# Weights handed over transposed, split from SBUF, and a mean of absolute values by a reduction and a product with ones

## The diff under test

kernel() hands over the four matrices and the weight transposed. The transposes of matrices and signs on TensorE go, with their banks and waits. ScalarE and VectorE split straight from the loaded tile in SBUF; VectorE writes the signs straight to half_sign. The absolute values are summed over the four blocks by one VectorE reduction, then over partitions by a product with ones, and ScalarE scales the sum into alpha2; four ScalarE activations and two DMAs go. `warm` no longer waits for ct_lo.

```diff
             def prep_hi(w, blocks=range(KD)):
+                act.wait_ge(s_nat[w], 16)
                 for k in blocks:
-                    n = prep_no[w, k]
-                    act.wait_ge(s_prep_ps, n + 1)
                     at = (w * KD + k) * D
-                    a.activation(ct_hi[:, at:at + D], prep_banks[n][:], ACT.Copy).then_inc(s_prep_hi, 1)
+                    a.activation(ct_hi[:, at:at + D], nat[:, w, k], ACT.Copy).then_inc(s_prep_hi, 1)
...
                 if fixed(i) and i == SIGNS:
-                    for k in range(KD):
-                        act.wait_ge(s_sign_ps, k + 1)
-                        a.activation(half_sign[:, k], sign_banks[k][:].bitcast(f16)[:, 0:D], ACT.Copy)\
-                         .then_inc(s_sign, 1)
+                    act.wait_ge(s_alpha_ps, 1)
+                    a.activation(alpha2[:], ps_alpha[:], ACT.Copy, scale=2.0 / D).then_inc(s_alpha, 1)
...
-                if fixed(i) and i in (1, 2):
-
-                    act.wait_ge(s_nat[WEIGHT], 16)
-                    for b in (FIRST_HALF, SECOND_HALF)[i - 1]:
-
-                        a.activation(silu[:], nat[:, WEIGHT, b], ACT.Abs, scale=2.0 / D,
-                                     accum_out=row_abs[:, b:b + 1]).then_inc(s_row_abs, 1)
-                        act.wait_ge(s_row_abs, b + 1)
...
-                    v.tensor_tensor(ct_lo[:, at:at + D], prep_banks[n][:], ct_hi[:, at:at + D].bitcast(f32),
+                    v.tensor_tensor(ct_lo[:, at:at + D], nat[:, w, k], ct_hi[:, at:at + D].bitcast(f32),
                                     ALU.subtract).then_inc(s_prep_lo, 1)
...
                     for b in range(KD):
-                        v.tensor_scalar(sign16[:, b], nat[:, WEIGHT, b], 0.0, -0.5, ALU.is_ge, ALU.add)\
-                         .then_inc(s_sign16, 1)
-                    dve.wait_ge(s_ident, 1)
-                    v.tensor_copy(ident16[:], ident[:]).then_inc(s_sign16, 1)
+                        v.tensor_scalar(half_sign[:, b], nat[:, WEIGHT, b], 0.0, -0.5, ALU.is_ge, ALU.add)\
+                         .then_inc(s_sign, 1)
+                    v.tensor_reduce(abs_sum[:], nat[:, WEIGHT].rearrange("p b o -> p o b"), AX.X, ALU.add,
+                                    apply_absolute_value=True).then_inc(s_abs_sum, 1)
...
-            def prep(w, blocks=range(KD)):
-                pe.wait_ge(s_nat[w], 16)
-                for k in blocks:
-                    n = prep_no[w, k]
-                    at_least(pe, s_prep_lo, prep_out(n, prep_banks[n]))
-                    transpose(prep_banks[n], lambda b: nat[:, w, b, k * P:(k + 1) * P]).then_inc(s_prep_ps, 1)
 
             def warm(times):
                 pe.wait_ge(s_prep_hi, 1)
-                pe.wait_ge(s_prep_lo, 2)
                 for _ in range(times):
-                    t.matmul(ps_prep[1][:], ct_hi[:, 0:P], ct_hi[:, 0:D], start=True, stop=True)
+                    t.matmul(ps_warm[:], ct_hi[:, 0:P], ct_hi[:, 0:D], start=True, stop=True)
...
-                if fixed(i) and i in PREPS:
-                    prep(PREPS[i])
                 if fixed(i) and i == SIGNS:
-                    pe.wait_ge(s_sign16, KD + 1)
-                    pe.wait_ge(s_prep_lo, len(prep_order))
-                    for k in range(KD):
-                        transpose(sign_banks[k][:].bitcast(f16), lambda b: sign16[:, b, k * P:(k + 1) * P], ident16)\
-                            .then_inc(s_sign_ps, 1)
+                    pe.wait_ge(s_abs_sum, 1)
+                    t.matmul(ps_alpha[:], ones[:], abs_sum[:], start=True, stop=True).then_inc(s_alpha_ps, 1)
...
             pe.wait_ge(s_ident, 1)
-            prep(0, range(1))
...
             last.then_inc(s_slot_ps, 1)
-            prep(0, range(1, KD))
-            prep(1)
-
-
             warm(8)
             transpose1(0)
             warm(7)
...
-             "ctx_w": np.ascontiguousarray(ctx_2048), "weight": np.ascontiguousarray(L0_ffn_weight),
+             "ctx_w": np.ascontiguousarray(np.transpose(ctx_2048, (0, 2, 1))),
+             "weight": np.ascontiguousarray(np.transpose(L0_ffn_weight)),
```

More of the change, by code:

```diff
@@ L59, in xattn_ffn @@
         ps_h2T, ps_m = bank("ps_h2T"), bank("ps_m")
-        ps_prep = [bank("ps_prep0"), bank("ps_prep1")]
+        ps_alpha, ps_warm = bank("ps_alpha"), bank("ps_warm")
         ps_rank, ps_chunk_sum, ps_first, ps_slot = ps_y[:, 0:E * NC], ps_m[:, 0:1], ps_h2T[:, 0:E + 1], ps_hT[:, 0:NT]
@@ L67, in xattn_ffn @@
         ct_lo = sb("ct_lo", [P, E * KD * D], f32r)
-        sign16 = sb("sign16", [P, KD, D], f16)
         half_sign = sb("half_sign", [P, KD, D], f32r)
@@ L71, in xattn_ffn @@
         bias_bc = sb("bias_bc", [P, D])
-        row_abs = sb("row_abs", [P, KD])
-        alpha_dram = nc.dram_tensor("alpha_dram", (D,), f32).ap()
-        ident, ident16 = sb("ident", [P, P]), sb("ident16", [P, P], f16)
+        abs_sum = sb("abs_sum", [P, D])
+        ident = sb("ident", [P, P])
         ones = sb("ones", [P, P])
@@ L159, in xattn_ffn @@
         s_ident, s_filled, s_masks, s_iotas = sem("s_ident"), sem("s_filled"), sem("s_masks"), sem("s_iotas")
-        s_prep_ps, s_prep_hi, s_prep_lo = sem("s_prep_ps"), sem("s_prep_hi"), sem("s_prep_lo")
-        s_row_abs, s_alpha_dram, s_alpha = sem("s_row_abs"), sem("s_alpha_dram"), sem("s_alpha")
-        s_sign16, s_sign_ps, s_sign = sem("s_sign16"), sem("s_sign_ps"), sem("s_sign")
+        s_prep_hi, s_prep_lo = sem("s_prep_hi"), sem("s_prep_lo")
+        s_abs_sum, s_alpha_ps, s_alpha = sem("s_abs_sum"), sem("s_alpha_ps"), sem("s_alpha")
+        s_sign = sem("s_sign")
         s_lane_off, s_lane_hot, s_table = sem("s_lane_off"), sem("s_lane_hot"), sem("s_table")
@@ L185, in xattn_ffn @@
         prep_no = {wk: n for n, wk in enumerate(prep_order)}
[L187 to L192, removed]
         def tile_of(buf, j):
@@ L237, in _ @@
             sp.dma_start(bias_bc[:], bias.partition_broadcast(P)).then_inc(s_bias, 16)
[L238 to L242, removed]
         @block.gpsimd
@@ L623, in scale @@
                 if fixed(j) and j == 0:
-                    dve.wait_ge(s_alpha, 16)
+                    dve.wait_ge(s_alpha, 1)
                 at_least(dve, s_m, j + 1)
@@ L722, in _, with transpose @@
             t.matmul(ps_first, chunk_sum[:], expert_before[:], start=True, stop=True).then_inc(s_rank_ps, 1)
-            def transpose(ps, src, identity=ident):
+            def transpose(ps, src):
                 for b in range(KD):
-                    last = t.transpose(ps[:, b * P:(b + 1) * P], src(b), identity[:])
+                    last = t.transpose(ps[:, b * P:(b + 1) * P], src(b), ident[:])
                 return last
-            def prep(w, blocks=range(KD)):
-                pe.wait_ge(s_nat[w], 16)
-                for k in blocks:
-                    n = prep_no[w, k]
-                    at_least(pe, s_prep_lo, prep_out(n, prep_banks[n]))
-                    transpose(prep_banks[n], lambda b: nat[:, w, b, k * P:(k + 1) * P]).then_inc(s_prep_ps, 1)
             def warm(times):
                 pe.wait_ge(s_prep_hi, 1)
-                pe.wait_ge(s_prep_lo, 2)
                 for _ in range(times):
-                    t.matmul(ps_prep[1][:], ct_hi[:, 0:P], ct_hi[:, 0:D], start=True, stop=True)
+                    t.matmul(ps_warm[:], ct_hi[:, 0:P], ct_hi[:, 0:D], start=True, stop=True)
             def transpose1(j):
```

## The computation

```python
def _L0_xattn_ref(hidden_states, token_ids, Wg, Wu, Wd):
    ...
    for e in range(E):
        g = jax.nn.silu(jnp.einsum('bsd,fd->bsf', hidden_states, Wg[e]))
        u = jnp.einsum('bsd,fd->bsf', hidden_states, Wu[e])
        y = jnp.einsum('bsf,df->bsd', g * u, Wd[e])
        out = jnp.where((expert_ids == e)[..., None], y, out)
...
    alpha = jnp.mean(jnp.abs(w), axis=tuple(range(1, w.ndim)), keepdims=True)
    bw = jnp.where(w >= 0, 1.0, -1.0) * alpha
...
x = x + _L0_xattn_ref(_layernorm(x, axis=-1), itok_BxS_13_99985, ctx_2048, ctx_2048, ctx_2048)
x = x + _L0_ffn_ref(_layernorm(x, axis=-1), L0_ffn_weight, L0_ffn_bias)
```

## Baseline

| what | value |
|---|---|
| median of 3 runs | 200.76 us (200.69 to 202.25) |
| profiled execution: span | 198.9 us |
| TensorE busy | 178.1 us (90%) |
| VectorE busy | 121.1 us (61%) |
| ScalarE busy | 82.6 us (42%) |
| GpSimd busy | 117.4 us (59%) |
| TensorE waits for ps_h2T's source h (ScalarE, line 408) | 3.4 us in 8 waits |
| TensorE waits for the first matrix's DMA | 2.8 us, once |
| TensorE waits for ct_lo ahead of `warm` | 1.6 us, once |

### Profiler output for the unedited kernel

The page is one execution under the profiler, slowest core; times in us unless marked ns, Lnnn a source line. Parts: engine busy times, 40 slices in busy tenths (PEclk is TensorE's granted clock), DMA queues, the critical chain, the costliest instruction groups (busy, mean ns, idle before and its releaser), DMA issues.

```text
span 198.9 us, 3852 instructions
## 1 busy us (share of the span) xinstructions
PE 178.1 (90%) x923; PEld 144.4 (73%) x924; DVE 121.1 (61%) x257; ACT 82.6 (42%) x145; POOL 117.4 (59%) x217
## 2 busy tenths in 40 slices
PE   0669999999999989999999999999999999999740
PEld 0567988888888867787878787878778787887430
DVE  4976889663755656565666556464656555555860
ACT  3664576393442536344342424252525334141400
POOL 3766676752062667566667675766757577554650
PEclk9999999999999999999999999999999999999996
DMA  5759983540200010101010100101010101101021
GB/s 146 278 129 350 391 280 120 161 109 0 53 2 3 0 53 3 53 0 53 2 53 0 53 12 40 53 0 53 0 53 0 53 3 54 53 0 56 2 105 53
DMA packets 6173, 14.32 MB, mean 72 GB/s; under 512 B 1296, under 2 KB 1296, under 8 KB 6160
## 3 DMA queue, kind: packets, MB, share of 16 engines
q0 software_dynamic: 2560, 8.39, 12.3%
q1 hardware_dynamic: 3600, 5.78, 8.6%
HBM read 9.97 MB, written 4.20 MB: 71 GB/s over the span
## 4 chain that ended last, share of the span: by engine, by line
POOL 26%; issue 20%; PE 12%; ACT 5%; DVE 4%; POOLq 2%; DVEq 0%; ACTq 0%
POOL rs L281 7%; POOL out_rows L314 6%; POOL out_rows_dram L321 5%; ACT h L408 5%; POOL var L278 3%; POOL nm L296 2%; PE ps_y L760 1%; PE ps_y L758 1%; PE ps_y L759 1%; POOL rs_in L288 1%; PE ps_m L789 1%; PE ps_z L760 1%; PE ps_z L759 1%; PE ps_z L758 1%; PE ps_m L790 1%
## 5 line engine op out<-in xcount | busy, mean ns | idle before, releaser
L408 ACT ACTIVATE h<-xs,nm,rs 128x512 f32<-128x512 f32 (+1 forms) x16 | 13.0, 814 | 51.2 <-POOL nm L296 51.2
L758 PE MATMUL ps_z<-ct_hi,hT_hi 128*128 x76 | 30.6, 402 | 0.0
L760 PE MATMUL ps_z<-ct_hi,hT_lo 128*128 x76 | 30.1, 396 | 0.0
L758 PE MATMUL ps_y<-ct_hi,gT_hi 128*128 x72 | 30.0, 417 | 0.0
L759 PE MATMUL ps_z<-ct_lo,hT_hi 128*128 x76 | 30.0, 394 | 0.0
L388 ACT ACTIVATE h<-xs,nm,rs_in 128x512 f32 x19 | 15.6, 820 | 31.3 <-POOL nm L291 31.2
L760 PE MATMUL ps_y<-ct_hi,gT_lo 128*128 x72 | 28.5, 396 | 0.0
L759 PE MATMUL ps_y<-ct_lo,gT_hi 128*128 x72 | 28.4, 394 | 0.0
L304 POOL TENSOR_TENSOR xs<-xs,bias_bc 128x512 f32 (+1 forms) x14 | 18.1, 1291 | 15.9 <-ACT h L408 14.9
L789 PE MATMUL ps_m<-half_sign,h2T_hi 128*128 128x512 f32 x60 | 25.0, 416 | 1.4 <-DVE h2T_lo L600 1.4
L633 DVE TENSOR_TENSOR gu<-ps_z,silu 128x512 f32<-128x512 f32 x19 | 13.1, 692 | 20.3 <-ACT silu L394 20.3
(11 more groups left out here) (166 smaller groups left out, 347.0 us busy)
## 6 DMA issues: line engine op xcount, KB each, us to landing
nat<-in_ctx_w SPq DMA_DIRECT2D x4, 1024.0 KB, 7.5
nat<-in_weight SPq DMA_DIRECT2D x1, 1024.0 KB, 13.4
xs<-in_x,token_of POOLq DMA_INDIRECT x16, 3.8
bias_bc<-in_bias SPq DMA_DIRECT2D x1, 256.0 KB, 12.7
alpha<-alpha_dram SPq DMA_DIRECT2D x1, 256.0 KB, 3.3
out_rows_dram<-out_rows,out_idx POOLq DMA_INDIRECT x14, 2.8
tid<-in_token_ids SPq DMA_DIRECT2D x1, 8.0 KB, 1.6
alpha_dram<-row_abs SPq DMA_DIRECT2D x1, 2.0 KB, 9.8
```

The source lines that it names most:

```text
L408: a.activation(h2[:], tile_of(xs, j), ACT.Identity, bias=nm2[:], scale=rs2[:]).then_inc(s_h2, 1)
L758: t.matmul(ps[:], hi[:, blk], c_hi, start=(k == 0), stop=False)
L760: last = t.matmul(ps[:], lo[:, blk], c_hi, start=False, stop=(k == KD - 1))
```

## Measured

The kernel now needs 1.8% more time.

The changed kernel took 204.51 us (median of 4 runs, 204.44 to 204.85), against 200.73 us before (median of 4): 3.78 us slower, ratio 1.0181 with a 95% interval of 1.0146 to 1.0216. The profiled execution's span is 202.4 us against 198.9.

The account below looks back on a forecast made before the run. TensorE was taken to set the pace from about 19 until past 70 us, then GpSimd's chain, fed by TensorE. A late start of +1.7 us less a gain of 1.0 made +0.7: 201.4 us, range 199.4 to 203.0.

Parts of the forecast that it names:

- a late start at half rate: Start: TensorE idles until h arrives, likelier than not falls to half rate; transpose and seven dummies take about 1.7 us longer.
- a gain of 1.0 us up to the ps_y product of item 2: What is left of the 1.3 us gain after the reduction delays gT_lo of item 2: about 1.0 us.
- the strided reduction of absolute values: VectorE, behind the sign operations' place: 2,048 elements, an estimated 2.3 us, delaying gT_lo of item 2.
- four unchanged subtractions for each matrix: VectorE keeps its work: the first ps_y product's gT_lo stays behind four unchanged subtractions, so most of the naive gain is lost.
- h of item 0: Start: after the first eight dummies at about 8.5 to 12, TensorE idles until h arrives at 16.8.
- The gain up to the first ps_y product: That product began at 29.33, its gT_lo was ready at 27.93: gain so far 1.3 us.
- TensorE set the pace: TensorE has no gap from about 19 to past 70 us; behind that GpSimd's chain paces the loop, fed by TensorE.
- The naive 3.5 us of lost transposes: TensorE: two sets of sixteen transposes, about 1.7 us each, and 0.9 of sign transposes removed, 0.9 product added: 3.5 us.
- The f32 product with ones of 512 columns: TensorE: one added f32 product of 512 columns, an estimated 0.9 us.

## Looking back

### Why the prediction was wrong

The prediction was 201.4 us in a range of 199.4 to 203.0, within 1% as the likeliest; the kernel took 204.51, 1.8% more than before. It added 1.7 us for a late start at half rate to a gain of 1.0 us up to the ps_y product of item 2, which made 0.7 us slower there. Measured, that product began 3.34 us later: the first product was 2.40 late, and nothing was gained behind it but 0.94 lost.

**The main cause.** The change takes 4.0 us of busy time from TensorE, and pays for it with three delays in the first 47 us. One is the strided reduction of absolute values on VectorE: 3.81 us long, ahead of gT_lo, which TensorE needs. With a copy of 512 elements in its place, which leaves out the mean, the kernel took 202.78 us, 1.73 less. The other two are TensorE's half rate at the start, and VectorE's splits with both operands in SBUF, which hold up GpSimd. With these two taken away as well (26 dummy products instead of 8, and a PSUM bank of zeros as the first operand, which leaves out the lo parts) it took 199.80 us, 2.98 less again, and 0.84 under the kernel before (200.64). So the three delays together cost 4.71 us, more than the loss of 3.78, and 0.84 us is what the rest of the change gains without them. The splits were not put right alone in the changed kernel, so their share by themselves is not shown.

**The half rate at the start was right, but not its weight in the sum.** The prediction thought it likelier than not that TensorE, idle after its dummy products, would fall back to half rate, and that the transpose of h and the seven dummies behind it would take 1.7 us longer. They took 1.74 longer by their starts: 0.77 against 0.41 us, and 3.13 against 1.75. The granted clock, by stretches of the changed kernel (us, busy time of PE, PEld, DVE, ACT, POOL, then the granted clock, DMA share, GB/s):

```profile
14.00:16.00 2.00, 0.00 (x0) 0.00 (x0) 2.00 (x4) 0.00 (x0) 1.53 (x3) 0.81 0.80 226
...
18.20:21.30 3.10, 3.10 (x9) 2.47 (x8) 2.08 (x4) 1.41 (x2) 2.24 (x5) 0.50 1.02 363
...
22.20:24.50 2.30, 2.30 (x12) 1.80 (x11) 0.90 (x3) 0.00 (x0) 1.75 (x3) 1.00 1.02 358
```

TensorE did nothing from about 12.2 to 17.4, the granted clock fell to 0.50 (1.2 GHz) within that time, stayed there through the dummies and was back at 1.00 (2.4 GHz) by 22.2. The Trainium skill's page "TensorE: Matmul & The Clock Gate", section "What's actually happening", says the same: the gate goes to half rate after idleness and opens after sustained work; this trace agrees, with 0.50 behind 5.3 us of idle time. Ahead of this fall the record reads 1.00 from the start, but the eight dummies at 8.57 took 3.58 us, against 2.08 in the kernel before, so they ran at half rate already, and the record cannot be relied on there.

The half rate also reached into the first two products, so that the first item's twelve ended 2.66 us late (the next transpose of h at 24.48 against 21.82). With the wait on ct_lo put back ahead of the dummies, and still no transposes, the first eight ran at half rate (3.42 us) but right in front of h; the seven behind it took 1.86 us, and the first product began 1.41 us earlier (203.91 us in all). So it was the idle time, more than the missing transposes themselves, that cost the start. With 26 dummies instead of 8 no fall was recorded, the seven dummies took 1.86 us, and the first product began 1.8 us earlier, yet the time fell by only 0.44 us, which is within the spread of the runs. The prediction added this term to the others, although another engine was late at the same place and covered it. Only with the reduction and the operands out of the way did the half rate show, 201.77 against 199.80 us.

**The splits were taken for unchanged work.** This is the first step of the prediction that failed: it said that VectorE keeps its work behind the transposes, four unchanged subtractions for each matrix. Their duration is unchanged (0.68 us each), but their first operand moved from PSUM to SBUF, and GpSimd paid. In the changed kernel's timeline:

```profile
32.49 2.49 DVE L557 TENSOR_TENSOR ct_lo<-nat,ct_hi 128x512 fp32r<-128x512 f32 x4
32.49 1.33 POOL L277 TENSOR_SCALAR nm<-mv,rs_in 128x1 f32<-128x1 f32 x1 [0.57 <-POOL rs_in L274]
33.95 0.82 ACT L373 ACTIVATE h<-xs,nm,rs_in 128x512 f32 x1 [0.89 <-POOL nm L277]
```

nm, 0.27 us at the other items up to here, took 1.33 beside the splits, and h waits for nm. The same at the start: two GpSimd operations of 0.24 and 0.58 us took 0.48 and 0.86, which is most of why h of item 0, for which the prediction kept the time of before, came 0.67 us later. The second of them, before and after:

```profile
14.35 0.58 POOL L281 TENSOR_TENSOR rs<-var,minus_half 128x1 f32<-128x1 f32 x1
...
14.73 0.86 POOL L267 TENSOR_TENSOR rs<-var,minus_half 128x1 f32<-128x1 f32 x1
```

The Trainium skill's page "SBUF — State Buffer", section "Who interferes with whom", states that a VectorE instruction with two SBUF inputs contends with a GpSimd instruction that reads SBUF, while one with at most one SBUF input, outside the modes that use both ports, does not. The runs agree: with 26 dummies and no reduction, putting the first operand into a PSUM bank brought nm of items 1 and 2 from 1.23 and 1.00 back to 0.27 us, and the kernel from 202.23 to 199.80 us. With the operand in PSUM and 8 dummies, the first transpose of h began at 16.87 instead of 17.44. One SBUF input is not harmless by itself, though: in that kernel rs took 0.90 us instead of 0.57 beside VectorE's four sign operations, which read and write SBUF (0.83 in the kernel before). The half rate and this contention lie in parallel: in the kernel without the reduction, taking away the half rate alone gave 0.55 us (202.78 to 202.23), the contention alone 1.01 (to 201.77), both 2.98 (to 199.80).

**The reduction was mis-sized, and so the gain of 1.0 us was lost.** This is the second step that failed, and the costlier one. The prediction gave the reduction 2.3 us, by its element count and the 0.68 us of 512-element operations (four times 0.68 would have been 2.7), and left a gain of 1.0 us up to the ps_y product of item 2. The gain up to the first ps_y product was as forecast: the first item's products ended 2.66 us late, and the ps_y product began 1.37 late, 1.3 gained where 1.3 was said. Then the reduction took 3.81 us, TensorE stood 1.28 us for gT_lo, and the product of item 2 began 3.34 us late. So 1.97 us were lost between the two ps_y products where the prediction had 0.3: 1.67 us more, which is over half of the 3.1 us by which it missed. Why it takes 1.86 ns an element was not separated; it reads with a step of 2,048 bytes, and no run here read the same number of elements in order.

**What held.** TensorE set the pace up to item 5, and the loop behind it moved with it: the distance of 3.4 us at 52.7 us is 3.5 at the end. The naive 3.5 us of lost transposes (3.4 by the terms that the prediction gave) were not to be had, because TensorE waited for VectorE where they had stood (1.0 us for gu at 26.1).

### What to carry to other kernels

Before work is taken off an engine, ask what it did besides: here the transposes, with the wait that set the dummy products behind them, had TensorE at full rate when h came, and their PSUM banks kept VectorE's splits from taking both operands from SBUF. Costs of the start do not add where two engines are late at the same place; take away both before pricing either. An operation moved into another engine's fixed order costs what stands behind it, so a long reduction belongs where no one waits (no run here moved it).

### What the runs showed of the hardware that was not expected

- A VectorE subtraction with both operands in SBUF is not slowed itself (0.68 us each way), but GpSimd operations of one element per partition beside a row of four of them last up to 1.33 us instead of 0.27. That one began with the first subtraction of the row, at 32.49, and ended at 33.82, just behind the second, which ended at 33.77.
- A VectorE sum of absolute values over four blocks, 2,048 f32 elements per partition at a step of 2,048 bytes, took 3.81 us, 1.86 ns an element; a subtraction of 512 took 0.68, 1.33 ns an element.
- The f32 product with ones of 512 columns, estimated at 0.9 us, held TensorE for 0.46 to 0.64 us by the starts in the four kernels without the reduction.
